# Order of the Q/K projections in the masked attention of a two-layer image transformer, and the PSUM banks that they use

### Which function is being tuned?

```python
h = _L0_tok_ref(x, ...)                                  # (128, 65, 128)
h = h + _L0_attn_ref(_layernorm(h), ...)                 # the masked attention
h = h + _L0_ffn_ref(_layernorm(h), ...)
h = h + _L1_attn_ref(_layernorm(h), ...)                 # the attention without mask
h = h + _L1_ffn_ref(_layernorm(h), ...)

def _L0_attn_ref(x, Wqkv, bqkv, Wout, bout, alphas_raw): # H, DH, ORDER, TOPK = 8, 64, 3, 64
    q, k, v = to_heads(x @ Wqkv + bqkv)
    scores = einsum('bhnd,bhmd->bhnm', q, k) * SCALE
    scores = where(scores < top_k(scores, TOPK)[..., -1:], -inf, scores)
    attn = softmax(scores)
    v_curr, res = v, 0
    for i in range(ORDER):
        v_curr = attn @ v_curr
        res = res + gelu(alphas_raw)[i] * v_curr
    return res.reshape(b, n, INNER) @ Wout + bout
```

### What was edited?

In the masked attention, `products` moves ahead of Q/K products 0 and 1 on TensorE, and Q/K products 2 and 3 move behind the class column and the value projection. ScalarE's copies follow: the exponential and the two copies of the products' results come first, then copy 0, the class column, copy 1, the values, copies 2 and 3. The banks of the four Q/K products go from 7, 6, 6, 7 to 6, 7, 6, 7, and TensorE's waits on those banks are adapted. The number and shapes of instructions, the operands and the second attention stay as they were.

```diff
-        QK_BANK, R_BANK, T_BANK, V_BANK, C_BANK = (((7, 6, 6, 7), (4, 5), 5, 4, 5) if masked else
+        QK_BANK, R_BANK, T_BANK, V_BANK, C_BANK = (((6, 7, 6, 7), (4, 5), 5, 4, 5) if masked else
...
             def step(t):
                 if masked:
-                    qk_out(t, 0)
-                    qk_out(t, 1)
                     exps(t)
                     product_out(t, 0)
                     product_out(t, 1)
-                    qk_out(t, 2)
-                    qk_out(t, 3)
+                    qk_out(t, 0)
                     cls_probs_out(t)
+                    qk_out(t, 1)
                     values_out(t)
                 else:
...
                     cls_probs_out(t)
                     qk_out(t, 1)
                     dist_out(t)
-                    qk_out(t, 2)
-                    qk_out(t, 3)
+                qk_out(t, 2)
+                qk_out(t, 3)
                 scaled_values_out(t)
...
                 if masked:
-                    if i == 0:
+                    if i == 0 and t.even:
+                        upto(pe, qk_sb, 4 * t.s - 1, 4 * pairs)
+                    elif i == 0:
+                        upto(pe, qk_sb, 4 * t.s - 1, 4 * pairs)
+                        upto(pe, o_added, t.h - 3, quads)
+                    elif i == 1:
                         upto(pe, qk_sb, 4 * t.s, 4 * pairs)
-                    elif i == 1 and not t.even:
-                        upto(pe, o_added, t.h - 3, quads)
-                    elif i == 2:
-                        upto(pe, qk_sb, 4 * t.s + 2, 4 * pairs)
+                    else:
+                        upto(pe, qk_sb, 4 * t.s + i - 1, 4 * pairs)
...
             def attend(t):
                 scores(t)
                 if masked:
+                    products(t)
                     project_qk(t, 0)
                     project_qk(t, 1)
-                    products(t)
+                    transpose_cls(t)
+                    project_v(t)
                     project_qk(t, 2)
                     project_qk(t, 3)
-                    transpose_cls(t)
-                    project_v(t)
                     transpose_probs(t)
```

### Where does the old version spend its time?

The page is one execution under the profiler, slowest core; times in us unless marked ns, Lnnn a source line. Parts: engine busy times, 40 slices in busy tenths (PEclk is TensorE's granted clock), DMA queues, the critical chain, the costliest instruction groups (busy, mean ns, idle before and its releaser), DMA issues. The chain is left out here.

```text
span 1789.7 us, 61620 instructions
## 1 busy us (share of the span) xinstructions
PE 1666.8 (93%) x24187; PEld 1217.0 (68%) x24187; DVE 1083.9 (61%) x3361; ACT 858.4 (48%) x2334; POOL 779.4 (44%) x932
## 2 busy tenths in 40 slices
PE   8999998999999999987899989999999999678897
PEld 3444444677777777774777647777777777478897
DVE  0000005888888888874566555676767676757764
ACT  0000004666666666643344456566666666356653
POOL 0000000788888888880011103355454545534444
PEclk9999998999999999998599999999999999789998
DMA  9887740000000000003000000000000000134322
GB/s 362 342 320 298 281 180 1 3 4 3 3 3 4 3 3 4 3 4 106 1 1 1 1 5 3 2 20 20 20 20 20 20 20 20 40 113 118 113 73 59
DMA packets 47213, 117.16 MB, mean 65 GB/s; under 512 B 10731, under 2 KB 29470, under 8 KB 46972
## 3 DMA queue, kind: packets, MB, share of 16 engines
q1 hardware_dynamic: 39198, 99.25, 15.5%
q0 software_dynamic: 6096, 12.94, 2.1%
q10 hardware_dynamic: 1678, 1.43, 0.3%
HBM read 96.80 MB, written 18.61 MB: 64 GB/s over the span
## 5 line engine op out<-in xcount | busy, mean ns | idle before, releaser
L1456 PE MATMUL ps<-xn,s_a_wqkv 128*128 128x260 f32 x1024 | 304.7, 416 | 28.8 <-ACT qk_a L856 25.4
L201 PE MATMUL ps<-x_chunk,s_w_tok 128*128 128x512 f32 x576 | 252.3, 599 | 6.4 <-DMA x_chunk<-in_x_main 6.4
L1456 PEld LDWEIGHTS ps<-xn,s_a_wqkv 128*128 128x128 f32 x1024 | 171.1, 193 | 87.7 <-ACT qk_a L856 48.9
L201 PEld LDWEIGHTS ps<-x_chunk,s_w_tok 128*128 128x128 f32 x576 | 109.9, 192 | 147.6 <-issue 147.6
L813 POOL TENSOR_TENSOR prob_a<-e_a,inv_sum_a 128x512 f32<-128x512 f32 x64 | 67.2, 1050 | 225.5 <-issue 125.2
L228 DVE SCALAR_TENSOR_TENSOR h<-ps,s_b_tok,s_pos 128x512 f32 (+1 forms) x16 | 11.3, 746 | 248.9 <-PE ps L209 248.9
L2105 POOL DMA_INDIRECT out<-h,xn x93 | 93.3, 1004 | 118.1 <-DVE h L2218 101.0
L1540 PE MATMUL ps<-s_a_wqkv,xn_pair_a 128*64 128x256 f32 x1024 | 139.1, 392 | 3.6 <-ACT weightsT_m L963 2.8
L1336 DVE TENSOR_REDUCE neg_max_a<-ps 128x8 f32<-128x520 f32 x128 | 89.3, 697 | 87.8 <-PE ps L1437 87.6
L868 ACT ACTIVATE resT_a<-ps 128x260 f32<-128x260 f32 x256 | 85.2, 386 | 95.4 <-PE ps L1506 62.0
L797 POOL TENSOR_TENSOR kept_a<-e_a,keep_a 128x585 f32<-128x585 f32 x64 | 87.4, 1366 | 82.4 <-issue 65.5
(11 more groups left out here) (278 smaller groups left out, 4307.9 us busy)
## 6 DMA issues: line engine op xcount, KB each, us to landing
x_chunk<-in_x_main SPq DMA_DIRECT2D x96, 768.0 KB, 8.7
xn<-pair_rows SPq DMA_DIRECT2D x93, 130.0 KB
pair_rows<-pad_rows_m SPq DMA_DIRECT2D x29, 130.0 KB
s_f_all<-in_f_w SPq DMA_DIRECT2D x2, 1024.0 KB
x_ends<-in_x_tail SPq DMA_DIRECT2D x16, 96.0 KB, 10.8
out<-h,xn POOLq DMA_INDIRECT x93
s_w_tok<-in_w_tok SPq DMA_DIRECT2D x6, 192.0 KB, 8.3
pair_rows<-rows_m,slot_i_m POOLq DMA_INDIRECT x65, 2.5
```

Source lines behind the costliest of these rows:

```text
L201: last = nc.tensor.matmul(ps[:, bank, :], w_tok[:, k, :], xb[:, s, k, :], start=(k == 0), stop=False)
L1456: nc.tensor.matmul(ps[:, QK_BANK[i], 0:QUAD], w_qkv[:, c * P:(c + 1) * P], xn[:, t.h * QUAD:(t.h + 1) * QUAD], start=True, stop=True).then ...
```

### How long did it take before?

| | before |
|---|---|
| median of three | 1790.33 us (1783.11 to 1791.54) |
| profiled execution: time, span | 1791.54 us, 1789.7 us |
| mean granted TensorE clock | 0.967 |
| TensorE matmul (PE) busy | 1666.8 us, 93% |
| weight loads (PEld) busy | 1217.0 us, 68% |
| VectorE (DVE) busy | 1083.9 us, 61% |
| ScalarE (ACT) busy | 858.4 us, 48% |
| GpSimd (POOL) busy | 779.4 us, 44% |
| Q/K projections, both attentions (L1456) | 304.7 us busy, 1024 instructions |

### Faster or slower?

The edit cost 0.67% of the run time.

| | before | after |
|---|---|---|
| median of seven runs | 1783.11 us (1778.59 to 1791.54) | 1796.31 us (1794.37 to 1799.28) |
| profiled execution: span, granted clock | 1789.7 us, 0.967 | 1794.6 us, 0.970 |

The ratio is 1.0067 (95% interval 1.005 to 1.0086): the change made the kernel 9 to 15 us slower. A gain of 14 us was forecast, from a time before of 1790 us, which was the median of three executions; over seven it is 1783.11 us.

A forecast was written before the change was run, and what follows sets the result against it. The prediction took TensorE to bound the masked attention. From 1790 us it took 19 us off for the joints and added 5 us for new waits, giving 1776 us, between 1762 and 1792.

The forecast's parts named there:

- The bound: Masked attention: TensorE bounds it, busy 99 of every 100 us, with VectorE and GpSimd at 84 and ScalarE at 63.
- The joints: TensorE's shape changes from scores to Q/K and Q/K to `products` go: about 0.3 us in each of 64 steps, 19 us.
- The new wait: `products` starts 1.07 us sooner and waits for ScalarE's scaled values: 0.15 us in each of 32 even steps, 5 us.
- no work is added or removed, so the change can only act through joints and new waits: Masked attention: only TensorE's joints between kinds of matmul (-19 us) and new waits (+5 us) can change the time.
- a rival: Scaling queued behind late Q/K copies holds `products` 0.6 us every step, 38 us against 19: 1809 us; slower by over 0.5%: 0.14.

### Why was the prediction wrong?

The forecast was 14 us faster: 19 us saved at the joints (the pauses of TensorE where one kind of matmul follows another of a different shape), less 5 us of new waits. The kernel became 9 to 15 us slower, with a ratio of 1.0067.

**The bound was right.** TensorE bounds the masked attention, 99 of 100 us busy before. It was about 95 of 100 after, with all other engines less busy too. `products` below are the 128 short matmuls of a step between probabilities and values, in quarters of the array; a step has one set of them, and even and odd steps alternate.

**The joints were right in kind and somewhat too large.** The forecast took 0.3 us off each of 64 steps. By the medians of the phases (that of `products` over both kinds of step) an odd and an even step together went from 15.22 to 14.94 us, and that includes a new wait of 0.18 us (the transposition of an odd step is 0.38 us longer than that of an even one, where it was 0.20 us longer), so the joints gave 0.46 us for two steps, 0.23 for one, 15 us in all. From the scores to `products` it takes 0.46 us where it took 0.63 to the Q/K products; Q/K products 2 and 3 take 0.77 us in front of the transposition where they took 1.07 in front of the values, of which the transposition takes back about 0.18.

**The new wait was of the right size by luck, and in the wrong place.** The forecast charged 0.15 us to each even step for the scaled values, but the way from the scores to `products` is 0.46 us in even and odd steps alike, so nothing was waited for there. What the trace shows is a wait of 0.18 us beyond the joint ahead of the class scores, which open the even step and need the last key copy of the step before: 6 us over 32 steps. With all even steps left as before, and the new order in odd steps with these late copies, the kernel took 1787.94 us, ratio 1.0021.

**The step that failed: "no work is added or removed, so the change can only act through joints and new waits".** It left out TensorE's own supply of instructions, and this is the main cause of the slowdown: the stalls where packets of instructions meet inside `products` grew from 3.5 to 20.8 us. The instructions of the fully unrolled loop come in packets of 16 KB, about one for every 128 matmuls with their weight loads. At such a boundary inside `products` the engine often stood until 2.35 to 2.68 us after the packet began. In the old order two long Q/K products (1.07 us for four weight loads and four matmuls) run ahead of `products`, and I read the difference as the work that is queued meanwhile. In the new order the even step runs class scores, scores and `products` without a break, about 3.1 us in some hundred and ninety short matmuls, and `products` begins 0.07 us after ScalarE's scaling, its last operand, is done. The stalls of over 0.25 us inside it are up to 2.04 us long.

Two facts tie them to the fetch. In all eight traces all 113 stalls stand at the same place, give or take one, in a count of 256 of TensorE's instructions. And twelve instructions put in ahead of the stage moved the stalls by 6 weight loads, that is 12 instructions, and raised them to 27.1 us.

Two more tie the time to them. With the even steps put back wholly into the old order they fell to 3.6 us, and the stage from the first full `products` to the last took 475.0 us, against 472.6 before and 488.2 with the change; the ratio of the times fell from 1.0067 to 1.0021. With the odd steps put back and the even steps new the kernel took 1804.48 us: the stalls were 22.5 us, 19.0 more than in the kernel before, and that same part of the stage took 492.2 us, 19.6 more. (Its even steps save nothing at their joints, as they wait 0.24 us for the scaling.)

Three rivals are out. With the odd steps put back ScalarE's key copies are as early as in the kernel before, and the stalls stay. Making the scaled values ready half a microsecond earlier left 19.6 us. And it is no luck of alignment that the old order has few such stalls: padded in the same way it showed 2.1 us, and with the even steps put back the 12 boundaries late in their `products` cost 0.51 us at most, where 13 such boundaries of the changed kernel cost 1.02 us or more each.

The Trainium skill, Runtime: NRT & Kernel Launch, "Instruction fetch mechanics", says that each engine's instructions are refilled in 16 KiB blocks of 256 and that the cost of crossing one is mostly hidden. The packets here agree in size (60 of them, 0.98 MB, from 400 to 700 us). That the stalls recur at one place in a count of 256 instructions agrees too. That the cost is hidden holds for the old order (3.5 us) and not for the new one (20.8 us).

**What was not seen at all: the clock at the start of the stage.** In the profiled execution before, the granted clock fell to the lower of its two levels (1.2 GHz) at 302.6 us for 17.1 us, although it was full, and TensorE about as busy, in the window ahead in both kernels (8.15 and 7.93 of 10 us). In the one after it stayed full there, and the first `products` came 7 us earlier; about 1 us of that is the new order itself, which puts `products` 1.2 us nearer to the start of a step. The other profiled executions go with the order of the odd steps: from 300 to 335 us the clock was low for 20.5 us in the old order with padding and for 13.7 us with the odd steps put back, and for 0 to 10.2 us in the four other kernels that have new odd steps. With one profile of each this is not isolated. The times of the kernel before fit: of 23 executions measured beside the later experiments, those with a mean clock of 0.972 took 1778 to 1780 us, those with 0.967 took 1784 to 1789 us. Their traces are not on record, so that this stretch separates them is an inference.

**The sum as it was.** Joints -15 us, late key copies +6, stalls inside `products` +17, the start -7. That is +1 us. The last `products` came 9 us later, so 8 us are left. Outside `products`, the gaps beyond the median gap at the same place in a step sum to 7.3 us after and 1.6 us before, from 340 to 790 us; 4.3 and 0.2 us of this are in Q/K products 0 and 1. Of the 7.3 us, 3.2 (of the 1.6, 1.2) end 2.1 to 3.0 us after a packet as well, the largest a gap of about a microsecond at 693.94 us. About 1.5 us are one value projection and the Q/K products 2 and 3 behind it, from 417.4 to 420.8 us, where the granted clock was at its lower level; it fell 1.4 us after the end of the longest stall. Some 2 us stay open. Why the stalls are long late in the even step's `products` was not settled, though `products` starting right on its last operand is unlikely to be the reason: with the scaling made plain the last operand was there 0.36 to 0.45 us ahead, and the stalls stayed. That the long Q/K products between the short matmuls cover the boundary is what the put-back even steps show; that they do it by filling a queue is a reading.

The forecast also had a rival, a scaling so late that it holds `products` up by 0.6 us in every step and makes the kernel slower. The direction came true and that mechanism did not.

### What carries over to other kernels?

A long matmul between two stretches of short ones is not only a switch of shape to be saved: here it also covered the next fetch of instructions, probably because work queues up while it streams. Before making a dense run of small matmuls in unrolled code denser, look for idle time "issue" within it and set the instruction packets beside it; a stall that ends a fixed time after a packet, that recurs at one place in a count of 256 instructions, and that moves when code ahead of it grows, is fetch. When medians of the phases fall and their means rise, the cause is irregular, and it is found in the few longest gaps.

### What did the runs show of the hardware?

- A packet boundary inside short matmuls cost TensorE up to 2.04 us; the gap ended 2.35 to 2.68 us after the 16 KB packet began (2.2 to 2.9 us over all eight traces), though the packet itself took 0.9 to 1.3 us from 480 to 600 us.
- All 113 such gaps of over 0.25 us in `products` stood at one place, give or take one, in a count of 256 TensorE instructions.
- Twelve more instructions ahead of the stage made the kernel about 0.3% slower in the old order, with 1.4 us less of stalls, and about 0.6% in the new one (across two sets of runs), with 6.3 us more of them. Only the second is explained by the boundaries.
- Two changes between full matmuls and quarters of the array or halves of it showed as 0.34 and 0.38 us between weight loads (Q/K products to `products`, values to transposition), and the new order gained 0.23 us per step at its joints.
- At the start of one stage the granted clock was at half for 17.1 us in one profiled execution and full in that of the changed kernel, which began `products` 7 us earlier. Executions of the kernel before with mean clocks of 0.967 and 0.972 lie some 8 us apart; that the same stretch separates them is an inference.
